# Two eight-channel heads in one row slot, at partitions 0 and 64, in a fused two-block attention kernel

## The edit

An eight-channel head now takes 48 rows for its products and two for the maxima, at partitions 0 to 49 or 64 to 113; even and odd heads share a slot, so the buffers have 10 slots in place of 20. MX and ST read only these rows. An ST step of an even head issues the matmuls of its odd neighbour too, alternating, and waits for both score banks; the odd step issues nothing. MX of cross takes the heads of a pair in turn. The spreads of self and cross, and the copies of their maxima, become two DMAs for one. Text and cam get row buffers of their own; the clearing on POOL and the wait for it go, and cam's key parts lie in the buffer of the other key parts. Count bookkeeping in the schedule is adapted.

```diff
--- before
+++ after
@@ -37,8 +37,8 @@
 JT = J // 128
 EPS = 1e-5
 STREAMS = 2
-READY0 = 4 + 2 + 4
-READY1 = 7
+READY0 = 4 + 2 + 2
+READY1 = 7 + 4
 PAIRS = B // STREAMS
 TWO_ONES = float(np.array([0x3F803F80], np.uint32).view(np.float32)[0])
 GH = 4
@@ -63,7 +63,21 @@
         self.per_bank = 512 // nk
         self.fills = GH * len(self.q_tiles) // self.per_bank
         self.scale = float(dh) ** -0.5
-        self.max_rows = 96 if dh == 8 else M_ROW
+        self.tiles = 2 if dh == 8 else 1
+        self.rows = 6 * dh
+        self.m_row = 48 if dh == 8 else M_ROW
+
+    def place(self, head):
+
+        return head % self.tiles * 64, head // self.tiles
+
+    def fill_parts(self, fill):
+
+        nqt = len(self.q_tiles)
+        if self.per_bank > 1:
+            return [divmod(fill * self.per_bank + r, nqt) for r in range(self.per_bank)]
+        pair, rest = divmod(fill, 2 * nqt)
+        return [(2 * pair + rest % 2, rest // 2)]
 SELF = Family("self", 20, 8, N, N, J)
@@ -156,7 +170,7 @@
     chain(c, 1, (14, "load", 0), (18, "ln", 0, 0), (19, "norm", 0, 0), (21, "lnT", 0, 0), (21, "k", SELF, 0), (23, "q", SELF, 0),
           (23, "load", 1), (26, "ln", 0, 1), (27, "norm", 0, 1), (28, "lnT", 0, 1), (29, "k", SELF, 1), (30, "q", SELF, 1))
     c = over["text", 0]
-    chain(c, 1, (3, "zeros", 0), (6, "spreadk", SELF, 0), (6, "spreadq", SELF, 0), (8, "v", SELF, 0))
+    chain(c, 1, (6, "spreadk", SELF, 0), (6, "spreadq", SELF, 0), (8, "v", SELF, 0))
     chain(c, 0, (11, "hsumT", 0), (13, "fin", 0))
     split, now = {}, [0]
@@ -234,7 +248,7 @@
     body += [("PV", (*units[-1], n_units - 1), 0), ("EVC", (n_groups - 1, n_units - 1), 0), ("EVT", (n_groups - 1,), 0)]
     for slot in sorted(placed):
         body += [(name, tuple(args), delta) for (name, *args), delta in placed[slot]]
-    body += [("zeros", (1,), 1), ("hsumT", (1,), 0), ("spreadk", (SELF, 1), 1), ("v", (SELF, 1), 1), ("spreadq", (SELF, 1), 1), ("fin", (1,), 0)]
+    body += [("hsumT", (1,), 0), ("spreadk", (SELF, 1), 1), ("v", (SELF, 1), 1), ("spreadq", (SELF, 1), 1), ("fin", (1,), 0)]
     for n in range(LEAD):
         fill_up(n_groups + n, seq[n][0].fills)
     for n in range(2):
@@ -352,13 +366,11 @@
         mean_var = per_stream("mean_var", [128, TT, 2])
         var_eps = per_stream("var_eps", [128, TT])
         rstd = per_stream("rstd", [128, TT])
-        q8, k8 = per_stream("q8", [128, 20, N], BF16), per_stream("k8", [128, 20, J], BF16)
+        q8, k8 = per_stream("q8", [128, 10, N], BF16), per_stream("k8", [128, 10, J], BF16)
         v8 = per_stream("v8", [128, JT, 20, HW])
-        qt_ = [a[:, 0:8, :] for a in q8]
-        kt_ = [a[:, 0:8, :] for a in k8]
-        qc_ = [a[:, 8:11, :].rearrange("p a b -> p (a b)").rearrange("p (h t) -> p h t", h=8) for a in q8]
-        kc_ = [a[:, 8:12, :].rearrange("p a b -> p (a b)").rearrange("p (h t) -> p h t", h=8) for a in k8]
+        qt_, kt_ = per_stream("qt", [128, 8, N], BF16), per_stream("kt", [128, 8, J], BF16)
+        qc_, kc_ = per_stream("qc", [128, 8, NQA], BF16), per_stream("kc", [128, 8, N], BF16)
         vt_ = [a[:, :, 0:8, :] for a in v8]
         vc_ = [a[:, 0:TT, 8:16, :] for a in v8]
         q_rows = {"self": q8, "cross": q8, "text": qt_, "cam": qc_}
@@ -373,7 +385,7 @@
         q_parts = per_stream("q_parts", [HALF, 3, 2, N], BF16)
         k_parts = per_stream("k_parts", [HALF, 3, 2, J], BF16)
         cq_parts = per_stream("cq_parts", [HALF, 3, 2, NQA], BF16)
-        ck_parts = per_stream("ck_parts", [HALF, 3, 2, N], BF16)
+        ck_parts = [a[:, :, :, 0:N] for a in k_parts]
         ca_wide = per_stream("ca_wide", [CD, CA, NQA])
         cam_out = [sb("cam_out", [NQA, D])] * STREAMS
@@ -381,7 +393,7 @@
         rest = [sb(f"rest{i}", [HALF, 512]) for i in range(2)]
         probs = sb("probs", [128, P_RING, GH, 512])
         neg_max = [sb(f"neg_max{i}", [128, GH * TT]) for i in range(2)]
-        m_parts = [sb(f"m_parts{i}", [128, TT, 2, GH], BF16) for i in range(2)]
+        m_parts = [sb(f"m_parts{i}", [128, TT, 2 * GH], BF16) for i in range(2)]
         mT = [sb(f"mT{i}", [2 * GH, N], BF16) for i in range(2)]
         o_sb = [sb(f"o_sb{i}", [128, N]) for i in range(2)]
         recip = [sb(f"recip{i}", [128, TT, GH]) for i in range(2)]
@@ -438,7 +450,6 @@
         rows_in = {f.name: [sem(f"rows_in_{f.name}{s}") for s in range(2)] for f in FAMILIES}
         var_done, rstd_done, xn_done = sem("var_done"), sem("rstd_done"), sem("xn_done")
         xh_done, xb_done, x_by_row = sem("xh_done"), sem("xb_done"), sem("x_by_row")
-        zeros_done = sem("zeros_done")
         wide_done, cv_done = sem("wide_done"), sem("cv_done")
         gate_done, gelu_done, ff_done = sem("gate_done"), sem("gelu_done"), sem("ff_done")
         cam_prod, cam_arg, cam_exp, cam_p = (sem(n) for n in ("cam_prod", "cam_arg", "cam_exp", "cam_p"))
@@ -461,7 +472,10 @@
         for s in (o_read, m_split):
             count_pairs(s, list(range(n_groups)))
         for par in range(2):
-            count_pairs(m_in[par], list(range(par, n_groups, 2)), 16)
+            per_pair[m_in[par].name] = 0
+            for n in range(par, n_groups, 2):
+                per_pair[m_in[par].name] += 16 * seq[n][0].tiles
+                place_in_pair[m_in[par].name, n] = per_pair[m_in[par].name]
         for s in (st_full, exp_done):
             count_pairs(s, list(range(GH * n_units)))
         count_pairs(pv_done, list(range(n_units)))
@@ -470,7 +484,7 @@
             count_pairs(c_in[s], [0], 32)
             count_pairs(y_out[s], [0], 16)
             for f in FAMILIES:
-                count_pairs(rows_in[f.name][s], [0], 16 * 2 * len(ROW_LOADS))
+                count_pairs(rows_in[f.name][s], [0], 16 * 2 * len(ROW_LOADS) * f.tiles)
                 for a in "qk":
                     count_pairs(parts_out[a, f.name][s], [0], 16 * 2)
@@ -503,7 +517,6 @@
         count(x_by_row, lambda seg: seg.of("ff2"))
         count(xb_done, lambda seg: seg.of("bias", "xcopy"))
         count(wide_done, lambda seg: seg.of("ctxT"))
-        count(zeros_done, lambda seg: seg.of("zeros"))
         count(cv_done, lambda seg: seg.of("xcopy"))
         count(gate_done, lambda seg: seg.of("ff1"))
         count(gelu_done, lambda seg: seg.of("gelu"))
@@ -633,8 +646,6 @@
                                 sp.wait_ge(ready0, READY0)
                                 if s == 1:
                                     sp.wait_ge(filled1, 2)
-                            elif f is SELF:
-                                sp.wait_ge(zeros_done, at(zeros_done, ("zeros", s)))
                             elif f is CROSS:
                                 sp.wait_ge(*taken(("EVT", last_group["self", s])))
                             else:
@@ -642,17 +653,20 @@
                             sp.sem_inc(passed, 1)
                         stored = parts_out[name[-1], f.name][s]
                         sp.wait_ge(stored, of_pair(stored, pair))
+                        slots = f.heads // f.tiles
                         for first, copies, q_part in ROW_LOADS:
-                            rows = slice(first * f.dh, (first + copies) * f.dh)
-                            if name == "spreadq":
-                                sp.dma_start(q_rows[f.name][s][rows, :, 0:f.nq],
-                                             q_scr[f.name][s][q_part:q_part + 1].rearrange("p (r h) t -> p r h t", r=f.dh)
-                                             .broadcast_to([copies, f.dh, f.heads, f.nq])).then_inc(rows_in[f.name][s], 16)
-                            else:
-                                cols = k_scr[f.name][s].shape[2]
-                                sp.dma_start(k_rows[f.name][s][rows, :, 0:cols],
-                                             k_scr[f.name][s][0:copies].rearrange("p (r h) t -> (p r) h t", r=f.dh))\
-                                    .then_inc(rows_in[f.name][s], 16)
+                            for tile in range(f.tiles):
+                                rows = slice(64 * tile + first * f.dh, 64 * tile + (first + copies) * f.dh)
+                                heads = slice(tile * slots, (tile + 1) * slots)
+                                if name == "spreadq":
+                                    sp.dma_start(q_rows[f.name][s][rows, :, 0:f.nq],
+                                                 q_scr[f.name][s][q_part:q_part + 1].rearrange("p (r h) t -> p r h t", r=f.dh)[:, :, heads, :]
+                                                 .broadcast_to([copies, f.dh, slots, f.nq])).then_inc(rows_in[f.name][s], 16)
+                                else:
+                                    cols = k_scr[f.name][s].shape[2]
+                                    sp.dma_start(k_rows[f.name][s][rows, :, 0:cols],
+                                                 k_scr[f.name][s][0:copies].rearrange("p (r h) t -> (p r) h t", r=f.dh)[:, heads, :])\
+                                        .then_inc(rows_in[f.name][s], 16)
```

(67 more changed lines are left out.)

## The program it belongs to

```python
# block 0: 20 heads of 8 channels
h1 = _ln(x, n1_g, n1_b);  x = _attn(h1, h1, q1, k1, v1, o1_w, o1_b, 20) + x        # "self"
h2 = _ln(x, n2_g, n2_b);  x = _attn(h2, context, q2, k2, v2, o2_w, o2_b, 20) + x   # "cross"
h3 = _ln(x, n3_g, n3_b);  a, g = split(h3 @ ff_w1 + ff_b1)
x = a * gelu(g) @ ff_w2 + ff_b2 + x
# block 1: 8 heads of 20 channels
hs = _mha(x @ Wq, enc @ Wk, enc @ Wv)                  # "text": 508 keys
ca_hs1 = _mha(ca_q1[:, indices, :], x, x)              # "cam": 96 distinct queries, 256 keys
ca_hs2 = _mha(ca_hs1 @ Wq, ca @ Wk_ca, ca @ Wv_ca)     # 4 keys
out = (hs + ca_hs2) @ Wout + b_out + x
# _attn, _mha: softmax(q k^T * dh ** -0.5) v, by heads
```

## Baseline

| | |
|---|---|
| median of 3 executions | 1326.73 us (1326.06 to 1333.17) |
| the profiled execution | 1332.6 us; its span 1330.8 us |
| TensorE matmul (PE) busy | 1029.1 us, 77% of the span |
| TensorE weight load (PEld) busy | 593.1 us, 45% |
| VectorE (DVE) busy | 698.7 us, 53% |
| ScalarE (ACT) busy | 611.4 us, 46% |
| GpSimd (POOL) busy | 176.9 us, 13% |
| mean granted TensorE clock | 0.856 |

### Its profile

The page is one execution under the profiler, slowest core; times in us unless marked ns, Lnnn a source line. Parts: engine busy times, 40 slices in busy tenths (PEclk is TensorE's granted clock), DMA queues, the critical chain, the costliest instruction groups (busy, mean ns, idle before and its releaser), DMA issues. The chain is left out here.

```text
span 1330.8 us, 22971 instructions
## 1 busy us (share of the span) xinstructions
PE 1029.1 (77%) x7024; PEld 593.1 (45%) x7024; DVE 698.7 (53%) x1524; ACT 611.4 (46%) x1340; POOL 176.9 (13%) x182
## 2 busy tenths in 40 slices
PE   4688896867768888886866888877686878887747
PEld 3343463543434345454444444545444434453524
DVE  4466665425345775533534576553353656646143
ACT  2364565342335466453234446645333535655524
POOL 3111001021111100102111110010211120001011
PEclk9997999795878899898578789989768879899868
DMA  5423212111223311211113230121221242103010
GB/s 122 77 47 71 38 37 69 36 30 43 43 51 54 72 30 36 69 37 52 38 26 64 50 68 24 36 69 37 58 37 30 54 85 42 42 8 87 13 45 11
DMA packets 63019, 64.46 MB, mean 48 GB/s; under 512 B 15080, under 2 KB 58700, under 8 KB 60780
## 3 DMA queue, kind: packets, MB, share of 16 engines
q1 hardware_dynamic: 61772, 62.44, 21.2%
q10 hardware_dynamic: 1120, 0.42, 0.1%
HBM read 42.68 MB, written 19.74 MB: 47 GB/s over the span
## 5 line engine op out<-in xcount | busy, mean ns | idle before, releaser
L1175 DVE TENSOR_REDUCE neg_max<-mx_bank 128x1 f32<-128x512 f32 (+3 forms) x640 | 419.9, 684 | 255.7 <-PE mx_bank L866 249.5
L1068 ACT ACTIVATE probs<-st_bank 128x512 f32<-128x512 f32 (+1 forms) x608 | 330.8, 568 | 196.9 <-PE st_bank L891 190.5
L866 PE MATMUL mx_bank<-k,q 96*128 96x256 bf16 (+3 forms) x832 | 275.4, 381 | 114.7 <-DVE neg_max L1175 31.4
L891 PE MATMUL st_bank<-q,k 128*128 128x256 bf16 (+1 forms) x1344 | 272.4, 290 | 72.1 <-DMA q<-mT 33.8
L891 PEld LDWEIGHTS st_bank<-q,k 128*128 128x128 bf16 x1344 | 124.6, 106 | 185.4 <-issue 82.5
L911 PE MATMUL o_bank<-probs,v 128*32 128x256 f32 (+2 forms) x2688 | 190.4, 406 | 5.5 <-ACT probs L1071 5.2
L866 PEld LDWEIGHTS mx_bank<-k,q 96*128 96x128 bf16 (+2 forms) x832 | 83.0, 108 | 189.4 <-DVE neg_max L1175 92.8
L911 PEld LDWEIGHTS o_bank<-probs,v 128*32 128x32 f32 (+1 forms) x2688 | 73.6, 117 | 83.8 <-issue 39.5
L807 PE MATMUL misc<-hT,w_ff 80*128 80x256 f32 x320 | 83.2, 406 | 8.5 <-ACT ff_a L1025 5.0
L1281 POOL TENSOR_TENSOR rstd<-var_eps,minus_half 128x2 f32<-128x2 f32 x24 | 16.8, 700 | 511.4 <-DVE var_eps L1122 511.4
L1050 ACT COPY o_sb<-o_bank 128x256 f32<-128x256 f32 (+1 forms) x112 | 39.6, 354 | 93.6 <-PE o_bank L911 93.6
(11 more groups left out here) (118 smaller groups left out, 1158.6 us busy)
## 6 DMA issues: line engine op xcount, KB each, us to landing
ks_cross<-k_parts SPq DMA_DIRECT2D x16, 240.0 KB, 3.0
k<-ks_cross SPq DMA_DIRECT2D x8, 480.0 KB
ks_text<-k_parts SPq DMA_DIRECT2D x16, 240.0 KB, 3.1
k<-ks_text SPq DMA_DIRECT2D x8, 480.0 KB
k<-ks_cross SPq DMA_DIRECT2D x8, 320.0 KB
k<-ks_text SPq DMA_DIRECT2D x8, 320.0 KB
ks_self<-k_parts SPq DMA_DIRECT2D x16, 120.0 KB, 2.4
qs_self<-q_parts SPq DMA_DIRECT2D x16, 120.0 KB, 2.4
```

The costliest lines, as they stand in the source:

```text
L866: last = nc.tensor.matmul(mx_bank[no % MX_BANKS][0:n_q, r * f.nk:(r + 1) * f.nk], q_rows[f.name][s][0:f.max_rows, GH * g + k, q0:q0 + n_q] ...
L891: last = nc.tensor.matmul(st_bank[no % ST_BANKS][0:ks, half * f.nq:(half + 1) * f.nq], k_rows[f.name][s][0:128, GH * g + k, kt * 128:kt * ...
L1068: last = nc.scalar.activation(probs[:, u % P_RING, k, 0:2 * f.nq], bank[:, 0:2 * f.nq], ACT.Exp, scale=f.scale)
L1175: nc.vector.tensor_reduce(neg_max[n % 2][0:n_q, fill * f.per_bank:(fill + 1) * f.per_bank], mx_bank[no % MX_BANKS][0:n_q, 0:f.per_bank * f ...
```

## Forecast, written ahead of the run

The prediction took TensorE to set the pace where the change acts, VectorE just behind. From 1326.7 us it took 30 and 24 us off and added 10: about 1280 us, 8 times in 10 within 1215 to 1320 us.

## On the chip

Run time went up by 4.3%.

The changed kernel takes 1406.33 us (median of 10 runs, 1375.78 to 1417.0) against 1327.92 us of the kernel before (10 runs): a ratio of 1.043, 95% interval 1.036 to 1.050. It is slower, by some 78 us between the medians; the ratio compares only those executions of each kernel that lie within 1.5% of its fastest, and so is smaller than the ratio of the medians. The profiled execution took 1397.59 us against 1332.6 us before; its span is 1395.6 us against 1330.8 us, and its mean granted TensorE clock is 0.780 where it was 0.856.

A forecast was written before the change was run, and what follows sets the result against it.

The forecast's parts named there:

- the way to slower: Attention: less busy TensorE lowers the clock from 1.00 towards 0.76, 64-row switches drain; +80 us, about 1350 us; slower 0.11.
- TensorE leads VectorE by 2 of 20 us, so side by side half of 60 us can be won: Eight-channel heads' stretches, some 600 us: VectorE is reached after 60 us at most; half, 30 us, was taken as gain.
- the wait for two of three score banks costs something: Score matmuls of a head pair: waiting for two of three banks was a reason to take only 30 of 60 us.
- three of the four waits for the self rows, 24 us, go with the clearing of the buffer: Turn of the pairs: self rows no longer wait for text attention and clearing; about 24 of 30.8 us should go.
- the copies of the maxima, now two transfers each, cost 10 us: Copies of maxima into the rows, already a 33.8 us TensorE wait, become two transfers each: 10 us added.

## Looking back

### Why the prediction was wrong

**The main cause.** The change made the kernel slower, by 78 us between the medians (1327.92 to 1406.33 us), because the row-maximum and score matmuls of the eight-channel heads work on 48 to 50 rows of the array instead of 96 to 128, and with them TensorE's granted clock stays at 1.2 GHz much longer: windows of 2 us at that level add up to 548 us of the span instead of 318, and the mean clock is 0.780 instead of 0.856. With these matmuls put back on all 128 partitions, and all else of the change left in, the kernel took 1334.02 us at a clock of 0.845. With the same whole-array form but 66 partitions it took 1500.37 us (1458.01 at the fastest) at 0.731. (Both leave out the separation of the two heads and the subtraction of the maxima; their counts of matmuls, columns and transfers are those of the changed kernel.) The zero rows of the kernel before looked like waste; they are what the fast clock came with.

**The step that failed.** The forecast added up a gain of 30 us from heads side by side, a gain of 24 us at the turn of the pairs and a cost of 10 us for more transfers. It had no term for the clock: it took the 1.00 of one stretch of the attention as given, and left a fall of the clock to the way to slower, at a chance of 0.11. That is the term that made the outcome: 230 us more at 1.2 GHz.

**What the low clock costs.** A group of four cross heads took 7.09 us at 2.4 GHz with 128 rows and 11.64 us at 1.2 GHz with 66, with the same count of instructions and columns; 39% of that low stretch is loss. Between these two kernels this agrees: the one with 66 rows has 740 us of low windows and the one with 128 has 342, and 39% of the 398 us more is 155 us, beside 160 us between the spans of their profiled executions (1491.4 and 1331.0 us). In the changed kernel a low stretch loses less: a piece of cross attention with the same 37 matmuls took 6.34 us before at 2.4 GHz and 8.16 us after at 1.2 GHz, a loss of 22%. Of its 230 us more of low windows that makes 51 to 90 us, an estimate from these two rates, beside 65 us between the profiled executions before and after.

**Step: TensorE leads VectorE by 2 of 20 us, so side by side half of 60 us can be won.** Failed. At 2.4 GHz a cross group took 6.78 us before and 6.70 us after. The matmuls do run side by side: the 960 score matmuls cover 114.9 us, and 182.9 us with the two neighbours in the same half of the array, at a clock nearly as low (0.767 against 0.780). The Trainium skill, "TensorEngine Tiling (Array Packing)", Theoretical Speedup, gives up to twice for a contraction of at most 64; this trace shows 1.6 times in covered time for the score matmuls. But TensorE does not set the pace alone: it hands two banks of maxima to VectorE and three banks of scores to ScalarE. Its waits for them grew, to 45.6 us for VectorE (31.4 before) and 36.0 us for ScalarE (22.6 before). They are as long, 43.9 and 35.6 us, with the neighbours in the same half, so the growth comes with the new arrangement or the low clock, and can't be called the freed time. The share by which one engine is busier than the next is not the time that relieving it gives. The same page, PSUM Bottleneck, says that tiling speeds up TensorE and not the emptying of its banks; the equal groups agree. Over the kernel with neighbours in the same half, side by side did win: a ratio of 1.043 (1.036 to 1.050) to the kernel before where that one has 1.066 (1.053 to 1.078), some 30 us by estimate, in which the slightly higher clock has a part that is not separated. It is the loss to the low clock that hides it.

**Step: the wait for two of three score banks costs something.** Right in direction. At 2.4 GHz a cross group took 6.78 us before, 7.09 us in the new arrangement on all rows and 6.84 us in it with half rows in the same half of the array. So the arrangement costs 0.06 to 0.31 us a group; the wait and the doubled transfers were not separated.

**Step: three of the four waits for the self rows, 24 us, go with the clearing of the buffer.** Failed: 30.8 us became 25.1 us. The clearing was not what ended that wait. The clearing, the issue of the query transfers of the self rows and the end of the wait for them, at one turn before:

```profile
643.38 1.43 POOL L1277 MEMSET q<- 128x1536 f32 x1 [1.90 <-DVE o_tok L1209]
...
663.55 1.90 SPq L648 DMA_DIRECT2D q<-qs_self  x3
...
676.98 0.61 PE L866 MATMUL mx_bank<-k,q 96*128 96x256 bf16 x2 [8.08 <-DMA q<-qs_self]
```

and after:

```profile
694.23 3.61 SPq L662 DMA_DIRECT2D q<-qs_self  x6
...
704.06 0.60 PE L881 MATMUL mx_bank<-k,q 48*128 48x256 bf16 x2 [6.56 <-DMA q<-qs_self]
```

Before, the clearing was over 18.7 us ahead of the first of these transfers, and the wait ended 13.43 us behind it; after, it ended 9.83 us behind it. The wait is the transfers' own time, and their place in the queue's order was not changed. I took the releaser (a DMA) for what the DMA itself had waited for.

**Step: the copies of the maxima, now two transfers each, cost 10 us.** Failed the other way: the wait for them fell from 33.8 to 22.0 us. The starting figure was misread as well: 18.1 of the 33.8 us belonged to cam, whose copies stay single (18.3 us after). The rest, 15.7 us for the other heads, fell to 3.7 us. With all rows and the doubled transfers the kernel stands at 1.006 (1.001 to 1.010) of the kernel before, so the arrangement without the half rows is worth nearly nothing in either direction.

**Step: the way to slower.** It named the right thing, a clock that falls, and gave it too little: 1350 us with a chance of 0.11. Its sum is off, too: it stretches some 350 us by about a third, which is 117 us and not 80, and would have given 1390 us. The reason was wrong as well. It made the clock follow how busy TensorE is. With neighbours in the same half TensorE was as busy as before (80% of the span, 77% before), and the clock was 0.767; with 66 rows it was busier still, 82% of the span, at 0.731. A low clock lengthens matmuls and so raises these shares by itself; what decides are windows of 20.00 us busy out of 20 that stay at 1.2 GHz. The Trainium skill, "TensorE: Matmul & The Clock Gate", Part 1, has the two levels of 1.2 and 2.4 GHz, which the trace shows, and lets the level follow how busy TensorE has recently been; here busy windows stayed at the low level, and the measurement decides. The switches into the 64-row form, the other half of that sentence, don't show: at 2.4 GHz the group with half rows in the same half of the array takes 6.84 us and the one on all rows 7.09 us.

**What stays open.** Why 66 rows in the whole-array form are slower (1500.37 us) than 48 and 50 rows in the half form one after another (1412.6 us): the number of rows alone doesn't order these two. The other stages show no such effect of the rows. The row-maximum matmuls of the text attention took 504 ns before and 495 ns after; the first matmuls of the feed-forward took 406 ns before and 448 ns after, but 458 ns with these heads on all 128 partitions, at next to no loss, and 406 ns with 66. One matmul over 128 rows added for each pair of heads raised the clock to 0.805 and left the time at 1402.32 us, so it doesn't settle how much work on all rows is needed. The values that the rows hold were not varied by themselves; in the kernel before, the queries' rows 48 to 119 were zero and the clock was 0.856 all the same, so nonzero values in the queries are not needed.

### What to carry to other kernels

Before packing two small heads into the halves of the array, read how often the clock falls to 1.2 GHz in the profile and how soon it comes back; if the kernel falls at each change of stage, matmuls over fewer rows can keep it there, and zero rows that look idle may pay for themselves. Price the relief of an engine by the period of the loop at the full clock, not by the engine's lead in busy share, because engines that hand a few banks back and forth can be slow together, as here, where a group took 6.78 us before and 6.70 us after. A wait that ends with a DMA can be the DMA's own time, as it was here for 13.43 us: look when it was issued before crediting a dependency that goes.

### What the runs showed of the hardware

TensorE can be busy 20.00 of 20 us for two windows running and remain at 1.2 GHz, when the row-maximum and score matmuls of the attention read 66 partitions (900 to 940 us of that run); with 128 partitions and the same columns it was busy 18.99 of 20 us at 2.4 GHz in the same stage (820 to 840 us of that run). Cutting these matmuls from 128 partitions to 66 with nothing else moved took the kernel from 1334.02 to 1500.37 us, or from 1325.71 to 1458.01 us between the fastest runs.
